# Last expert stage: second product with the nodes moving, turned back afterwards, and gathers five experts ahead

**Trace summary.** The page is one execution under the profiler, slowest core; times in us unless marked ns, Lnnn a source line. Parts: engine busy times, 40 slices in busy tenths (PEclk is TensorE's granted clock), DMA queues, the critical chain, the costliest instruction groups (busy, mean ns, idle before and its releaser), DMA issues. The chain is left out here.

```text
span 2599.3 us, 36092 instructions
## 1 busy us (share of the span) xinstructions
PE 2080.0 (80%) x10849; PEld 1284.4 (49%) x10850; DVE 1574.2 (61%) x2490; ACT 949.7 (37%) x1768; POOL 769.7 (30%) x707
## 2 busy tenths in 40 slices
PE   4888888888885564999976287999999999733997
PEld 1444444444442554777742233777345876332554
DVE  1289999999995168233338666776584774145211
ACT  3744444444441221455530122665004663010111
POOL 3166766767662000444454000000000000001333
PEclk7989898899887755899989588999999999856999
DMA  3555545445444330677644312100002001153884
GB/s 127 168 137 139 134 135 136 134 135 137 136 135 103 121 117 0 214 261 259 227 121 136 119 47 66 67 20 1 19 36 72 26 14 42 57 182 97 225 224 92
DMA packets 206221, 300.26 MB, mean 116 GB/s; under 512 B 114695, under 2 KB 126674, under 8 KB 202038
## 3 DMA queue, kind: packets, MB, share of 16 engines
q0 software_dynamic: 98272, 142.08, 19.5%
q1 hardware_dynamic: 107862, 157.06, 19.2%
HBM read 243.72 MB, written 54.96 MB: 115 GB/s over the span
## 5 line engine op out<-in xcount | busy, mean ns | idle before, releaser
L565 POOL DMA_INDIRECT p_s<-node_table,p_srci x320 | 460.4, 1439 | 146.1 <-issue 74.2
L1956 PE MATMUL g_psO<-g_h,g_ring 125*125 125x257 f32 x1600 | 373.1, 388 | 20.2 <-DVE g_ring L2088 10.9
L1956 PEld LDWEIGHTS g_psO<-g_h,g_ring 125*125 125x125 f32 x1600 | 297.2, 190 | 92.8 <-DVE g_stage L2082 26.5
L700 PE MATMUL p_psW<-e_w,p_hid 64*125 64x512 f32 x640 | 270.3, 665 | 74.9 <-ACT p_w L585 50.8
L585 ACT ACTIVATE p_w<-p_psW 125x512 f32<-125x512 f32 x320 | 188.9, 590 | 360.4 <-PE p_psW L700 272.7
L708 PE MATMUL p_psM<-p_msg,p_to 125*32 125x384 f32 x648 | 281.8, 589 | 30.9 <-DVE p_msg L627 19.4
L627 DVE TENSOR_TENSOR p_msg<-p_w,p_s 125x1536 f32<-125x1536 f32 x160 | 273.5, 1750 | 0.0
L712 PE MATMUL p_psM<-p_msg,p_to 125*32 125x256 f32 x648 | 242.3, 462 | 0.0
L711 PE MATMUL p_psM<-p_msg,p_to 125*32 125x256 f32 x648 | 233.8, 449 | 0.0
L710 PE MATMUL p_psM<-p_msg,p_to 125*32 125x256 f32 x648 | 218.6, 471 | 0.0
L590 ACT ACTIVATE p_of<-e_node_ids,e_rise 125x314 bf16<-125x314 f16 x320 | 177.1, 554 | 8.8 <-PE p_psC L717 6.9
(11 more groups left out here) (342 smaller groups left out, 3748.7 us busy)
## 6 DMA issues: line engine op xcount, KB each, us to landing
p_ring<-in_L_ffn_weights SPq DMA_DIRECT2D x32, 1025.0 KB
slot_rows<-p_y POOLq DMA_DIRECT2D x70, 256.0 KB
p_w1s<-in_L_ffn_w SPq DMA_DIRECT2D x16, 1024.0 KB
p_w2s<-in_L_ffn_w SPq DMA_DIRECT2D x16, 1024.0 KB
hidden<-p_h SPq DMA_DIRECT2D x40, 250.0 KB, 3.2
p_hid<-hidden SPq DMA_DIRECT2D x160, 62.5 KB
g_rb<-receiver_rows SPq DMA_DIRECT2D x16, 610.4 KB
p_x<-x SPq DMA_DIRECT2D x3, 2500.0 KB
```

Of the source, the lines that this page charges most:

```text
L565: pool.indirect_dma_start(s[:, b, c, :, :].rearrange("p k u -> p (k u)"), None, node_table, bass.IndirectOffsetOnAxis(ap=srci[:, b, c:c + ...
L700: nc.tensor.matmul(psW[c % 2][0:P, :], hid[part, b, c // 2, :], w4[part, :], start=True, stop=True)\
L1956: last = nc.tensor.matmul(psO[0:P, j, 0:HW], ring[:, i % RING, j * P:(j + 1) * P], h[:, s, hd, :], start=s == 0, stop=s == T - 1)
```

**Timings so far.**

| What | Value |
|---|---|
| time, median of 3 runs | 2605.75 us (2601.85 to 2608.96) |
| the profiled execution's own time | 2601.14 us |
| its span | 2599.3 us |
| mean granted TensorE clock | 0.873 |
| TensorE busy | 2080.0 us (80%) |
| VectorE busy | 1574.2 us (61%) |
| ScalarE busy | 949.7 us (37%) |
| GpSimd busy | 769.7 us (30%) |
| DMA queue of GpSimd (indirect transfers) | 142.08 MB, 19.5% of 16 engines' span |
| DMA queue of SyncE | 157.06 MB, 19.2% of 16 engines' span |

**Task.**

```python
x = x + _L0_gnn_ref(_layernorm(x, axis=-1), edge_attr_4, edge_attr_8, edge_index, ...)
x = x + _L0_ffn_ref(_layernorm(x, axis=-1)[None], ...)[0]
x = x + _L1_gnn_ref(_layernorm(x, axis=-1), edge_index, ...)
x = x + _L1_ffn_ref(_layernorm(x, axis=-1)[None], ...)[0]
...
    def _L1_ffn_ref(x, gate_weight, w1, b1, w2, b2):
        B, S, D = (8, 1024, 512)
        E, DFF = (16, 512)
        CAPACITY = 2
        Bx, Sx, Dx = x.shape                      # 1, 1250, 512 here
        num_experts = gate_weight.shape[1]
        k = Sx // num_experts * CAPACITY          # 156 nodes per expert
        logits = jnp.einsum('bsd,de->bse', x, gate_weight)
        affinity = jax.nn.softmax(logits, axis=-1).transpose(0, 2, 1)
        gating, index = jax.lax.top_k(affinity, k)
        x_in = jnp.take_along_axis(x[:, None, :, :], index[..., None], axis=2)
        h = jax.nn.gelu(jnp.einsum('bekd,edh->bekh', x_in, w1) + b1[None, :, None, :])
        x_e = jnp.einsum('bekh,ehd->bekd', h, w2) + b2[None, :, None, :]
        weighted = gating[..., None] * x_e
        out = jnp.zeros_like(x)
        idx_flat = index.reshape(Bx, num_experts * k)
        vals_flat = weighted.reshape(Bx, num_experts * k, Dx)
        out = out.at[jnp.arange(Bx)[:, None], idx_flat].add(vals_flat)
        return out
```

**Patch.** In the last stage the second product is computed transposed: the weights are stationary in 128 x 128 pieces and the 156 nodes move, as in the first product. ScalarE adds the bias, now one number per partition, while it copies the result from PSUM to SBUF; TensorE turns it back with eight transposes per expert, which stand one expert later in its order; VectorE multiplies by the gate straight from PSUM. The bias is loaded as 128 rows of four numbers and not as one row copied to 78 partitions. The gathers run five experts ahead of the scatters and no longer three (the buffers remain four). In the first graph network the table of groups holds the count of windows and the count passed so far in place of the last window and an offset that could be negative, and the loops run over a positive count.

```diff
@@ -298,22 +298,17 @@
...
-                n_window = tick(nc.vector.tensor_scalar(tabi[:, 0:1], ext[:, 0:1], WIN_BITS, None, ALU.arith_shift_right))
+                tick(nc.vector.tensor_scalar(tabi[:, 0:1], ext[:, 0:1], WIN_BITS, None, ALU.arith_shift_right))
                 n = tick(nc.vector.tensor_tensor(span[:], ext[:, 1:2], ext[:, 0:1], ALU.subtract))
                 tick.wait(n)
                 n = tick(nc.vector.tensor_scalar(span[:], span[:], WIN_BITS, None, ALU.arith_shift_right))
                 tick.wait(n)
                 nc.vector.tensor_copy(length[:], span[:]).then_inc(len_ok, 1)
-                tick.wait(n_window)
-                n_window = tick(nc.vector.tensor_copy(tab[:, 0:1], tabi[:, 0:1]))
                 v.wait_ge(cum_mm, 1)
-                n = tick(nc.vector.tensor_copy(tab[:, 3:4], psN[0:G, :]))
-                tick.wait(n_window)
+                tick(nc.vector.tensor_scalar(tab[:, 1:2], length[:], 1.0, None, ALU.add))
+                n = tick(nc.vector.tensor_copy(tab[:, 2:3], psN[0:G, :]))
                 tick.wait(n)
-                tick(nc.vector.tensor_tensor(tab[:, 2:3], tab[:, 3:4], tab[:, 0:1], ALU.subtract))
-                n = tick(nc.vector.tensor_scalar(tab[:, 1:2], length[:], tab[:, 0:1], 1.0, ALU.add, ALU.add))
-                tick.wait(n)
-                n = tick(nc.vector.tensor_scalar(tab[:, 3:4], length[:], tab[:, 3:4], 1.0, ALU.add, ALU.add))
+                n = tick(nc.vector.tensor_scalar(tab[:, 3:4], length[:], tab[:, 2:3], 1.0, ALU.add, ALU.add))
                 tick.wait(n)
                 nc.vector.tensor_copy(tabi[:, 1:TAB], tab[:, 1:TAB]).then_inc(tab_ok, 1)
 
@@ -656,14 +651,17 @@
                         if not (last and b == 1):
                             products(g + 1, j + b, 1 - b)
                         window = row(v, g, 0, most=WINS - 1)
-                        end = row(v, g, 1, least=1, most=WINS)
-                        off = row(v, g, 2, least=-WINS)
+                        spread = row(v, g, 1, least=1, most=WINS)
+                        passed = row(v, g, 2)
                         flushes = row(v, g, 3, least=1, most=G * WINS)
                         if not (first and b == 0):
                             v.wait_ge(flushed, g)
-                        with v.If(end > window + 1):
-                            with v.Fori(window + 1, end) as t:
-                                further(t, t + off, g)
+                        with v.If(window + spread > window + 1):
+                            with v.Fori(1, spread) as t:
+                                further(nc.s_assert_within(
+                                    window + t, 1, WINS - 1, skip_runtime_bounds_check_because="window + spread - 1 "
+                                    "is the window of the group's largest receiver less its shift, below WINS"),
+                                        passed + t, g)
                         v.wait_ge(summed, g + 1)
                         v.wait_ge(flushed_more, flushes)
                         keep(b, window, g)
@@ -725,9 +723,8 @@
                 def body(j, first, last):
                     for b in range(2):
                         g = 2 * j + b
-                        window = row(pe, g, 0, most=WINS - 1)
-                        end = row(pe, g, 1, least=1, most=WINS)
-                        off = row(pe, g, 2, least=-WINS)
+                        spread = row(pe, g, 1, least=1, most=WINS)
+                        passed = row(pe, g, 2)
                         if not (last and b == 1):
                             path_weights(g + 1, j + b, 1 - b, 1, False)
                         pe.wait_ge(to_ok, g + 1)
@@ -740,10 +737,10 @@
                         pe.wait_ge(of_ok, C * (g + 1))
                         pe.wait_ge(key_ok, g + 1)
                         numbers(b, b, counted)
-                        with pe.If(end > window + 1):
-                            with pe.Fori(window + 1, end) as t:
-                                pe.wait_ge(to_more, t + off)
-                                pe.wait_ge(flushed_more, t + off)
+                        with pe.If(spread > 1):
+                            with pe.Fori(1, spread) as t:
+                                pe.wait_ge(to_more, passed + t)
+                                pe.wait_ge(flushed_more, passed + t)
                                 sums(2, b, summed_more)
                                 numbers(2, b, counted_more)
                 loop(pe, body)
@@ -2209,15 +2206,16 @@
         w1s = sb("w1s", [128, W, KD, H])
         w2s = sb("w2s", [128, W, KH, D])
         b1s = sb("b1s", [128, W, KH])
-        b2s = sb("b2s", [CH, W, D])
+        b2s = sb("b2s", [128, W, D // 128])
         xg = sb("xg", [CH, W, 2, D])
         xgt = sb("xgt", [128, 2, KD, CAP_E])
         ht = sb("ht", [128, 2, KH, CAP_E])
-        yb = sb("yb", [CH, 2, 2, D])
+        yt = sb("yt", [128, 2, KD, CAP_E])
         y = sb("y", [CH, 2, 2, D])
         psT = pb("psT", [128, 2, 512])
         psH = pb("psH", [128, 2, 512])
         psY = pb("psY", [128, 2, 512])
+        psB = pb("psB", [128, 2, 512])
         norm = Norm(nc, ctx, "p8_norm", T, eps[:])
 
         x_in = sem("x_in")
@@ -2282,10 +2280,10 @@
                           .then_inc(w1_in[u], 16)
                         sp.dma_start(b1s[:, u, :], b1[bass.ds(e * 128, 128), :]).then_inc(w1_in[u], 16)
                         if not first:
-                            sp.wait_ge(yb_ok, 2 * (e - W + 1))
+                            sp.wait_ge(yt_ok, 2 * (e - W + 1))
                         sp.dma_start(w2s[:, u, :, :], w2[bass.ds(e * H, H), :].rearrange("(k p) h -> p k h", p=128))\
                           .then_inc(w2_in[u], 16)
-                        sp.dma_start(b2s[:, u, :], b2[bass.ds(e, 1), :].broadcast_to([CH, D])).then_inc(w2_in[u], 16)
+                        sp.dma_start(b2s[:, u, :], b2[bass.ds(e * 128, 128), :]).then_inc(w2_in[u], 16)
                 rounds(sp, load)
 
             @block.gpsimd
@@ -2308,11 +2306,11 @@
 
                 pool.wait_ge(slots_ok, 2)
                 pool.wait_ge(stored, 32)
-                for e in range(W - 1):
+                for e in range(W + 1):
                     gather(e)
                 for e in range(NE):
-                    if e + W - 1 < NE:
-                        gather(e + W - 1)
+                    if e + W + 1 < NE:
+                        gather(e + W + 1)
                     for c in range(2):
                         pool.wait_ge(y_ok, 2 * e + c + 1)
                         if e and c == 0:
@@ -2385,14 +2383,10 @@
                     for u in range(W):
                         e, b, new = W * i + u, u % 2, first and u < 2
                         for c in range(2):
-                            v.wait_ge(down, 2 * e + c + 1)
-                            if not new:
-                                v.wait_ge(y_ok, 2 * (e - 1))
-                            nc.vector.tensor_tensor(yb[:, b, c, :], psY[0:CH, c, :], b2s[:, u, :], ALU.add).then_inc(yb_ok, 1)
-                            v.wait_ge(yb_ok, 2 * e + c + 1)
+                            v.wait_ge(back, 2 * e + c + 1)
                             if not new and c == 0:
                                 v.wait_ge(added, 32 * (e - 1))
-                            nc.vector.tensor_scalar(y[:, b, c, :], yb[:, b, c, :], gate[:, c, bass.ds(e, 1)], None,
+                            nc.vector.tensor_scalar(y[:, b, c, :], psB[0:CH, c, :], gate[:, c, bass.ds(e, 1)], None,
                                                     ALU.mult).then_inc(y_ok, 1)
                 rounds(v, outputs)
 
@@ -2467,13 +2461,27 @@
                     e, b = W * i + u, u % 2
                     pe.wait_ge(w2_in[u], 32 * i + 32)
                     pe.wait_ge(ht_ok, 4 * e + 4)
+                    for m in range(KD):
+                        if m % 2 == 0 and not first:
+                            pe.wait_ge(yt_ok, 2 * e - 2 + m // 2 + 1)
+                        for k in range(KH):
+                            last = nc.tensor.matmul(psY[:, m // 2, (m % 2) * CAP_E:(m % 2 + 1) * CAP_E],
+                                                    w2s[:, u, k, m * 128:(m + 1) * 128], ht[:, b, k, :],
+                                                    start=k == 0, stop=k == KH - 1)
+                        if m % 2:
+                            last.then_inc(down, 1)
+
+                def rows_back(i, u, first):
+
+                    e, b = W * i + u, u % 2
+                    pe.wait_ge(yt_ok, 2 * e + 2)
                     for c in range(2):
                         if not first:
-                            pe.wait_ge(yb_ok, 2 * e - 2 + c + 1)
-                        for k in range(KH):
-                            last = nc.tensor.matmul(psY[0:CH, c, :], ht[:, b, k, c * CH:(c + 1) * CH], w2s[:, u, k, :],
-                                                    start=k == 0, stop=k == KH - 1)
```

(26 more changed lines are left out.)

**Estimate beforehand.** TensorE was taken to bound the last stage, scatter-adds close behind: first scatter 6 us later, ten loaded periods 8 us less, last five 20 us less, together 20 to 22 us less; forecast 2586 us, between 2570 and 2600.

**Effect.** The kernel now needs 1.7% less time.

The changed kernel took 2561.73 us (median of 4 runs, 2560.65 to 2565.45) against 2607.36 us before, a ratio of 0.9828 with a 95% interval of 0.9804 to 0.9851. In a second set of runs, beside the experiments, it took 2575.19 us against 2614.53 us, 0.985 (0.9828 to 0.9873), where I had put 0.983 to 0.986 for a repetition.

What follows compares the result with a forecast made beforehand.

Steps and rivals of the forecast that it cites:

- the next limit: Last stage: TensorE bounds the kernel, scatter-adds close behind; not all of the 2 us per expert arrives.
- the order of the scatters: Last stage: each scatter waits until the one before has landed, a period near 12.2 us where landing is slow.
- ten periods: Last stage, weights loading: ten periods fall from 12.6 to about 11.8 us, 8 us less.
- landing of 8.85 us: Last stage: scatter landing 8.85 us after issue while weights load, 3.56 us at the end with weights loaded.
- TensorE's time per expert: Last stage: about 10.3 us per expert after the change, from 11.9, with eight transposes at about 1 us.
- The first scatter: Last stage: comes about 6 us later, as turned rows wait behind the next expert's products.
- The last five steps: End of last stage, weights loaded, TensorE's pace as bound: periods fall to about 8.5 us, 20 us less.
- The edge table: First graph network: its change replaces register arithmetic and was given no gain.
- The slower side: Last stage: faster weight loads crowd DMA engines, landing about 9.7 us, period 13 us, time about 2619 us; slower given 0.06.

Runs made afterwards that it cites:

- old transfers put back: Changed kernel plus a 156 KB copy of one row to 78 partitions per expert and second weights asked for after the gate product: 2574.66 us, 0.9851 of before.
- edge table alone: Kernel before with only the first graph network's new edge table, last stage as before: 2612.17 us against 2613.76, ratio 0.9995.

**Why the prediction was wrong.**

The direction and the shorter work on TensorE were right, the next limit was not, and the size was half of what was measured: about 20 us forecast, 39 and 46 us measured in two sets of runs, 36.8 us of it read from the last stage of the two profiles.

**The main cause of the gain.** In the old kernel one loop set the pace of the last stage: a gather landed (8.4 us), its rows were turned (0.76), went through both products (4.28 and 6.88), bias and gate, and only behind that expert's scatter was the next gather issued, 25 us for two experts. Gathers five ahead opened this loop: alone they took 11.4 us off the time, and TensorE, which had been busy for 47 of 50 us, had no gap left. From there TensorE was the limit, and the transposed product, 4.24 us and 0.87 us of turning back in place of 6.88, brought the step per expert from 11.7 to 9.94 us and the stage from 197.9 to 174.2 us.

**The step that failed.** I did not let the full gain of TensorE through, because I took the order of the scatters for the next limit. In the old kernel a scatter had waited until the one before it landed, 8.85 us after its issue, and with two issues per expert that made a period (from one expert's first scatter to the next one's) of 12.2 us. So I put ten periods at about 11.8 us while the weights still load. They measured 9.95 us (2404.84 to 2504.38), which is 18.5 us in the sum. Two things were wrong in this step. First, the wait was one of GpSimd for a landing, and the chain that set the old pace did not pass through it: that chain went through the scatters that waited for VectorE's product. With the gathers alone moved to five ahead, twelve experts waited for a landing and TensorE, from 2420 to 2560 us, never did; with the weights put off as well, so that only the last scatter waited, the last stage took the same 197.9 us. And in the changed kernel with the bytes and the moment of the old transfers put back, scatters waited for landings of up to 8.6 us, steps of up to 11.97 us appeared, and the stage was 174.3 us against 174.2 without. Second, it took the landing of 8.85 us as a constant, told of next.

**Landing was taken as fixed.** With 8.85 us every time, the scatters would have fallen some 2.2 us further behind TensorE with each expert (an estimate, 12.2 less 9.94), and the lag would have grown until the two buffers between them were full. In the kernel with the old transfers put back they ran 2 to 4 us behind those of the changed kernel from the third expert to the twelfth, no further, and TensorE had no gap: landing became shorter for the scatters that were late. In the traces it goes with the time between the request for weights and the expert's first scatter. With the weights asked for late in the changed kernel, and no other edit, landing took 8.92 us where they were asked for 0.5 us ahead of the scatter and 5.37 us where it was 2.9 us. In the old product with the gathers five ahead they were asked for 0.2 to 2.6 us behind the start of the scatter, and landing took 7.5 to 9.2 us; put off there until the scatters had landed, they left a median of 6.8 us in place of 8.2. The changed kernel asks for them when ScalarE has read the product, 5.6 to 5.8 us ahead of the scatter, and the median was 5.7 us, against 8.6 with the new edge table alone. The bytes of the copied bias count for less: taking them out in the old product moved the median from 8.6 to 8.2 us, adding as many to the changed kernel from 5.4 to 6.4 us over the whole stage.

**The other terms.** TensorE's time per expert, put at 10.3 us, was 9.94: the turn cost 0.54 us and not 0.76 where it followed other work at once, and turning back 0.87 and not 1. The first scatter came 5.7 us later after the first gather (30.3 us against 24.6), as forecast with 6. The last five steps were put at 8.5 us and measured 8.55 (2504.38 to 2547.12); what I took off for them, 20 us, was too much, as they had taken 11.3 us before and not 12.6, so 13.6 us were gained there. Ten loaded steps gained 28.8 us (12.83 to 9.95 us each) where I had 8. Together 28.8 + 13.6 - 5.7 is 36.7 us. The edge table was given nothing, and alone it measured 0.9995 of the time before, within its interval of 1.

**The slower side.** I had feared that faster weight loads would crowd the DMA engines and stretch landing. They did get crowded, 0.98 busy in place of 0.85, and landing became shorter all the same, as told above. The danger lay elsewhere, and I had not named it: the transposed product with the gathers still three ahead took 2719.82 us, 4% more than before, since turning back stands one expert later and closes the gather loop over one expert, 22.2 us each, part of it at a lowered clock (0.79 granted on average from 2490 to 2540 us).

**What stays open.** That landing follows the distance to the request for the weights is read from scatters that came at different distances by themselves; no run set this distance in steps, so something that goes along with it could have a part. And the first set of runs gave 46 us, of which the last stage explains 37; the second set, 39 us, needs no other source.

**What to carry to other kernels.**

A wait in a timeline is a limit only if the chain of waits goes through it: before a busy or waiting queue is put into a sum as a period, look whether the engine at the end of the chain ever stood idle for it. When an operation is moved later in a software pipeline, close the loop again, from the result to the issue that stands behind it in another engine's order and back: the prefetch distance has to grow with it, and here one and the same product was worth 1.5% less or 4% more time by that distance alone. The time that a transfer takes to land belongs to the moment in which it is asked for and should be read again for the new order, not carried over: here a scatter that came late stood further from the request for the weights and landed sooner, and the wait cost nothing.

**What the runs showed of the hardware.**

- The landing of a small scatter did not follow the share of time in which the DMA engines were busy: a median of 8.6 us at 0.84 with the weights asked for 0.4 us ahead of the expert's first scatter to 2.6 us behind its start (edge table alone, 2420 to 2520 us), 5.7 us at 0.98 with the weights 5.6 to 5.8 us ahead of it. In one and the same kernel it ran from 8.92 us with 0.5 us between weights and scatter to 5.37 us with 2.9 us.
- 156 to 160 KB more per expert, where the DMA share was already 0.99 and 1.01 in two profiles of the changed kernel, cost the stage next to nothing (174.3 to 174.5 against 174.2 us). In the stretch from 2470 to 2505 us the transfers rose from 273 and 280 GB/s to 289 to 294, and the share that the profile gives to 1.07 and 1.08: a share near 1 was not yet the end of what the engines moved.
- Eight transposes of a 128 x 78 tile of 32-bit floats took 0.87 us, 0.11 us each, in a dense stream at a granted clock of 1.00, though the mean of one is given as 273 ns: in a pipelined stream the chain, not the mean of one, is the price.
